# Four 32-column tiles on TensorE in an attention layer, with the denominators split by halves of the queries

**Trace summary.** The page is one execution under the profiler, slowest core; times in us unless marked ns, Lnnn a source line. Parts: engine busy times, 40 slices in busy tenths (PEclk is TensorE's granted clock), DMA queues, the critical chain, the costliest instruction groups (busy, mean ns, idle before and its releaser), DMA issues.

```text
span 585.2 us, 12565 instructions; the slowest of 8 cores (581.6 to 585.2 us)
## 1 busy us (share of the span) xinstructions
PE 531.9 (91%) x4545; PEld 245.2 (42%) x4545; DVE 248.9 (43%) x413; ACT 345.0 (59%) x473; POOL 177.6 (30%) x207
## 2 busy tenths in 40 slices
PE   0578999899899999999999999999999999999986
PEld 0334344444444444444444434444444444444443
DVE  2164344545443542433223245544345343444562
ACT  2524265666666766566676667666676665765151
POOL 4000144421222111100112125554535444333351
PEclk9999999999999999999999999999999999999999
DMA  8999700111105100100004566112222221120103
GB/s 184 182 213 175 125 1 2 39 38 37 36 6 106 37 26 12 37 1 2 2 2 58 88 123 94 55 55 73 73 73 73 73 73 53 57 74 37 72 1 144
DMA packets 18220, 38.25 MB, mean 65 GB/s; under 512 B 3417, under 2 KB 9585, under 8 KB 18161
## 3 DMA queue, kind: packets, MB, share of 16 engines
q1 hardware_dynamic: 7745, 26.84, 14.5%
q0 software_dynamic: 10416, 10.62, 13.4%
HBM read 39.68 MB, written 8.39 MB: 82 GB/s over the span
## 4 chain that ended last, share of the span: by engine, by line
PE 73%; ACT 7%; issue 6%; DMA 6%; DVE 5%; POOL 1%; ACTq 0%; DVEq 0%; SPq 0%; POOLq 0%
PE fb L592 35%; PE sc L670 12%; PE pv_o L688 8%; PE pv_d L692 8%; PE sc L595 4%; ACT p_sb L828 4%; DMA wv<-wqkv 4%; PE fb L595 2%; ACT xn_b L811 1%; DMA k_fm<-x 1%; DVE stats L717 1%; DMA x_in<-x 1%; DVE stats L718 1%; PE fb L641 1%; PE fb L639 1%
## 5 line engine op out<-in xcount | busy, mean ns | idle before, releaser
L828 ACT ACTIVATE p_sb<-sc 128x1024 bf16<-128x1024 f32 (+1 forms) x320 | 268.1, 891 | 130.0 <-PE sc L670 129.6
L563 POOL TENSOR_TENSOR p_sb<-p_sb,tri_sb 128x256 bf16<-128x256 bf16 x128 | 86.7, 689 | 305.1 <-ACT p_sb L828 304.2
L688 PE MATMUL pv_o<-p_sb,v_sb 128*64 128x512 bf16 (+3 forms) x640 | 111.5, 349 | 2.7 <-POOL p_sb L563 1.6
L692 PE MATMUL pv_d<-p_sb,ones 128*64 128x512 bf16 (+3 forms) x640 | 109.4, 347 | 0.0
L670 PE MATMUL sc<-qa,k_fm 64*128 64x512 bf16 (+3 forms) x640 | 91.8, 349 | 14.7 <-ACT p_sb L828 11.8
L592 PE MATMUL fb<-wv,xnt 128*64 128x512 bf16 x608 | 76.1, 383 | 1.3 <-DVE wq L789 0.9
L581 POOL TENSOR_TENSOR wq<-wq,bfn_bc 128x512 f32<-128x512 f32 x32 | 40.6, 1289 | 75.9 <-DVE xn_b L734 58.0
L592 PE MATMUL fb<-xnt,wk 128*64 128x512 bf16 x496 | 61.8, 383 | 0.9 <-DVE qa L767 0.9
L592 PE MATMUL fb<-xnt,wq 128*64 128x512 bf16 x496 | 60.9, 382 | 0.0
L670 PEld LDWEIGHTS sc<-qa,k_fm 64*128 64x128 bf16 x640 | 24.8, 93 | 77.2 <-issue 71.3
L688 PEld LDWEIGHTS pv_o<-p_sb,v_sb 128*64 128x64 bf16 x640 | 36.9, 110 | 34.5 <-issue 6.1
(11 more groups left out here) (78 smaller groups left out, 436.9 us busy)
## 6 DMA issues: line engine op xcount, KB each, us to landing
x_in<-x SPq DMA_DIRECT2D x22, 512.0 KB, 4.1
y<-wq SPq DMA_DIRECT2D x16, 512.0 KB, 2.7
xnt<-x SPq DMA_DIRECT2D x6, 512.0 KB, 3.7
k_fm<-x SPq DMA_DIRECT2D x4, 512.0 KB, 9.2
wq<-wqkv POOLq DMA_DIRECT2D x2, 1024.0 KB, 37.4
wk<-wqkv POOLq DMA_DIRECT2D x2, 1024.0 KB, 44.3
wq<-wffn POOLq DMA_DIRECT2D x1, 2048.0 KB, 17.5
wk<-wproj POOLq DMA_DIRECT2D x1, 2048.0 KB, 18.7
```

Of the source, the lines that this page charges most:

```text
L563: e.tensor_tensor(part, part, tri01[:].unsqueeze(1).broadcast_to((128, 2, 128)), ALU.mult).then_inc(s_mask, 1)
L688: e.matmul(pv_o[64 * hd:64 * hd + 64, off:512], v_sb[:, ki, (2 * p + hd) * 64:(2 * p + hd + 1) * 64], p_sb[:, n % P_BUFS, hd, off:512], st ...
L692: i = e.matmul(pv_d[64 * hd:64 * hd + 64, off:512], ones[:], p_sb[:, n % P_BUFS, hd, off:512], start=(ki == 0), stop=(ki == 4 * g + 3), ti ...
L828: e.activation(p_sb[:, n % P_BUFS, :, off:512], sc[:, n % 2, :, off:512], AF.Exp, bias=0.0, scale=0.125).then_inc(s_exp, 1)
```

**Timings so far.**

| what | value |
|---|---|
| time, median of 3 | 586.48 us |
| profiled execution, its own time | 586.77 us |
| span of its slowest core | 585.2 us |
| TensorE busy | 531.9 us (91%) |
| ScalarE busy | 345.0 us (59%) |
| VectorE busy | 248.9 us (43%) |
| GpSimd busy | 177.6 us (30%) |
| chain that ended last, by engine | PE 73%, ACT 7%, issue 6%, DMA 6%, DVE 5% |
| the same by line | dense L592 35%, scores L670 12%, value sums L688 8%, denominators L692 8% |
| TensorE's granted clock | 0.9 or more of full speed in all 40 slices |

**Task.**

```python
# x: (8, 2048, 1024), 16 heads of 64
h   = layernorm(x)
qkv = h @ Wqkv + bqkv                                  # Wqkv (1024, 3072)
att = softmax(causal(q @ k.T * 64 ** -0.5)) @ v        # per head
x   = x + (att @ Wproj + bproj)
h2  = layernorm(x)
x   = x + h2 @ W.T + b + (h2 @ V_r) @ C.T              # W (1024, 1024), V_r and C of rank 32
```

**Modification.** Dense chains between the attention steps and value sums go in four tiles of 32 columns, where they went in two of 64. The denominators go in four tiles as well: one for each head and each half (256) of the 512 queries, with 32 columns of ones; they are computed after every second batch for four key steps (`DS`, with a semaphore of its own), and the exponentials' buffers are freed by them. The reciprocals thus stand in a half-wide tile `r_h`, each in 32 rows, and eight transfers from SyncE's queue spread them over `r_sb`. The copy of the value sums `o_sb` has two buffers, and the product `NM` stands one batch later. To make room the bias `bpj_bc` takes the place of `bv_bc`.

```diff
@@ schedule
+    def sums(j):
+        g, p, b = batches[j]
+        for ki in (2 * b, 2 * b + 1):
+            steps.append(("PV", first[batches[j]] + ki % 2, g, p, ki))
+        if b % 2 == 1:
+            for ki in range(2 * b - 2, 2 * b + 2):
+                steps.append(("DS", first[batches[j]] + ki - 2 * b, g, p, ki))
+        if b == 2 * g + 1:
+            steps.append(("NE", NP * g + p, g, p))
...
         if j > 0:
-            g0, p0, b0 = batches[j - 1]
-            for ki in (2 * b0, 2 * b0 + 1):
-                steps.append(("PV", first[batches[j - 1]] + ki % 2, g0, p0, ki))
-            if b0 == 2 * g0 + 1:
-                steps.append(("NE", NP * g0 + p0, g0, p0))
-        if j > 1:
-            g0, p0, b0 = batches[j - 2]
-            if b0 == 2 * g0 + 1:
-                steps.append(("NM", NP * g0 + p0, g0, p0))
+            if j > 2 and batches[j - 3][2] == 2 * batches[j - 3][0] + 1:
+                g1, p1, _ = batches[j - 3]
+                steps.append(("NM", NP * g1 + p1, g1, p1))
+            sums(j - 1)
@@ sync_program
+                elif s[0] == "NE":
+                    m = s[1]
+                    sy.wait_ge(s_rd, m + 1)
+                    if m > 0:
+                        sy.wait_ge(s_ao, m)
+                    for row in range(0, 128, 32):
+                        for q in range(2):
+                            e.dma_start(out=r_sb[row:row + 32, 256 * q:256 * q + 256],
+                                        in_=r_h[row // 64 * 64 + 32 * q:row // 64 * 64 + 32 * q + 32, m % 2, :]).then_inc(d_rb, DMA16)
@@ tensor_program, dense chain
-                        for c in (0, 64):
-                            i = e.matmul(bank(n)[c:c + 64, :], lhsT(kc)[:, c:c + 64], rhs(kc), start=(kc == 0),
+                        for c in range(0, 128, 32):
+                            i = e.matmul(bank(n)[c:c + 32, :], lhsT(kc)[:, c:c + 32], rhs(kc), start=(kc == 0),
                                          stop=(kc == KC - 1), tile_position=(0, c), skip_group_check=True)
@@ tensor_program, sums
+                    for row in range(0, 128, 32):
+                        i = e.matmul(pv_o[row:row + 32, off:512], v_sb[:, ki, 128 * p + row:128 * p + row + 32],
+                                     p_sb[:, n % P_BUFS, row // 64, off:512], start=(ki == 0), stop=(ki == 4 * g + 3),
+                                     tile_position=(0, row), skip_group_check=True)
+                    i.then_inc(s_pv, 1)
+                elif s[0] == "DS":
...
                     for hd in range(2):
-                        e.matmul(pv_o[64 * hd:64 * hd + 64, off:512], v_sb[:, ki, (2 * p + hd) * 64:(2 * p + hd + 1) * 64],
...
-                    for hd in range(2):
-                        i = e.matmul(pv_d[64 * hd:64 * hd + 64, off:512], ones[:],
...
+                        for q in range(2):
+                            lo = max(off - 256 * q, 0)
+                            if lo < 256:
+                                row = 64 * hd + 32 * q
+                                i = e.matmul(pv_d[row:row + 32, lo:256], ones[:, 0:32], p_sb[:, n % P_BUFS, hd, 256 * q + lo:256 * q + 256],
+                                             start=(ki == 0), stop=(ki == 4 * g + 3), tile_position=(0, row), skip_group_check=True)
+                    i.then_inc(s_ds, 1)
@@ vector_program, NM
-                    dv.wait_ge(s_rd, m + 1)
-                    e.tensor_tensor(qa[:, p, g * 512:(g + 1) * 512], o_sb[:], r_sb[:], ALU.mult).then_inc(s_ao, 1)
+                    dv.wait_ge(d_rb, 8 * DMA16 * (m + 1))
+                    e.tensor_tensor(qa[:, p, g * 512:(g + 1) * 512], o_sb[:, m % 2, :], r_sb[:], ALU.mult).then_inc(s_ao, 1)
@@ scalar_program, NE
-                    e.activation(r_sb[:], pv_d[:], AF.Ln, bias=0.0, scale=1.0).then_inc(s_ld, 1)
+                    e.activation(r_h[:, m % 2, :], pv_d[:, 0:256], AF.Ln, bias=0.0, scale=1.0).then_inc(s_ld, 1)
```

More of the change, by code:

```diff
@@ L287, in schedule @@
             g0, p0, b0 = batches[j - 1]
-            for ki in (2 * b0, 2 * b0 + 1):
-                steps.append(("PV", first[batches[j - 1]] + ki % 2, g0, p0, ki))
-            if b0 == 2 * g0 + 1:
-                steps.append(("NE", NP * g0 + p0, g0, p0))
-        if j > 1:
-            g0, p0, b0 = batches[j - 2]
-            if b0 == 2 * g0 + 1:
-                steps.append(("NM", NP * g0 + p0, g0, p0))
+            if j > 2 and batches[j - 3][2] == 2 * batches[j - 3][0] + 1:
+                g1, p1, _ = batches[j - 3]
+                steps.append(("NM", NP * g1 + p1, g1, p1))
+            sums(j - 1)
+    sums(len(batches) - 1)
     g, p, b = batches[-1]
-    for ki in (2 * b, 2 * b + 1):
-        steps.append(("PV", first[batches[-1]] + ki % 2, g, p, ki))
-    steps.append(("NE", NP * g + p, g, p))
     steps.append(("NM", NP * g + p, g, p))
@@ L377, in build_nc @@
         bfn_bc = E(nc.sbuf_tensor("bfn_bc", [128, D], F32))
-        bpj_bc = E(nc.sbuf_tensor("bpj_bc", [128, D], F32))
-        o_sb = E(nc.sbuf_tensor("o_sb", [128, 512], F32))
+        o_sb = E(nc.sbuf_tensor("o_sb", [128, 2, 512], F32))
         r_sb = E(nc.sbuf_tensor("r_sb", [128, 512], F32))
+        r_h = E(nc.sbuf_tensor("r_h", [128, 2, 256], F32))
         tri01 = E(nc.sbuf_tensor("tri01_sb", [128, 128], BF16))
@@ L398, in build_nc @@
         fb = E(nc.psum_tensor("fb", [128, 2, 512], F32))
+        bpj_bc = bv_bc
         w_st = wq
@@ L423, in build_nc @@
         d_bp = E(nc.semaphore("d_bp"))
+        d_rb = E(nc.semaphore("d_rb"))
         d_vc = E(nc.semaphore("d_vc"))
@@ L431, in build_nc @@
         s_pv = E(nc.semaphore("s_pv"))
+        s_ds = E(nc.semaphore("s_ds"))
         s_const = E(nc.semaphore("s_const"))
@@ L535, in sync_program @@
                     e.dma_start(out=bfn_bc[:], in_=bffn_d.rearrange("(a b) -> a b", a=1).broadcast_to((128, D))).then_inc(d_bf, DMA16)
+                    sy.wait_ge(s_ue, evacuated("V", G - 1, 3, 1))
                     e.dma_start(out=bpj_bc[:], in_=bproj_d.rearrange("(a b) -> a b", a=1).broadcast_to((128, D))).then_inc(d_bp, DMA16)
+                elif s[0] == "NE":
[7 more added lines that the diff above has]
+                                        in_=r_h[row // 64 * 64 + 32 * q:row // 64 * 64 + 32 * q + 32, m % 2, :]).then_inc(d_rb, DMA16)
                 elif s[0] == "OUT":
@@ L681, in tensor_program @@
                     pe.wait_ge(s_ue, evacuated("V", ki // 4, ki % 4, p // 4))
+                    if ki == 0 and m > 0:
+                        pe.wait_ge(s_oe, m)
+                    for row in range(0, 128, 32):
[4 more added lines that the diff above has]
+                elif s[0] == "DS":
+                    _, n, g, p, ki = s
+                    off = 128 * max(0, ki - 4 * g)
+                    m = NP * g + p
                     if ki == 0:
@@ L684, in tensor_program @@
                         if m > 0:
-                            pe.wait_ge(s_oe, m)
                             pe.wait_ge(s_ld, m)
                     for hd in range(2):
-                        e.matmul(pv_o[64 * hd:64 * hd + 64, off:512], v_sb[:, ki, (2 * p + hd) * 64:(2 * p + hd + 1) * 64],
-                                 p_sb[:, n % P_BUFS, hd, off:512], start=(ki == 0), stop=(ki == 4 * g + 3),
-                                 tile_position=(0, 64 * hd), skip_group_check=True)
-                    for hd in range(2):
-                        i = e.matmul(pv_d[64 * hd:64 * hd + 64, off:512], ones[:],
-                                     p_sb[:, n % P_BUFS, hd, off:512], start=(ki == 0), stop=(ki == 4 * g + 3),
-                                     tile_position=(0, 64 * hd), skip_group_check=True)
-                    i.then_inc(s_pv, 1)
+                        for q in range(2):
[5 more added lines that the diff above has]
+                    i.then_inc(s_ds, 1)
         def vector_program(e):
@@ L737, in vector_program @@
                     dv.wait_ge(s_pv, last_step[m] + 1)
-                    if m > 0:
-                        dv.wait_ge(s_ao, m)
-                    e.tensor_copy(o_sb[:], pv_o[:]).then_inc(s_oe, 1)
+                    if m > 1:
+                        dv.wait_ge(s_ao, m - 1)
+                    e.tensor_copy(o_sb[:, m % 2, :], pv_o[:]).then_inc(s_oe, 1)
                 elif s[0] == "NM":
@@ L826, in scalar_program @@
                     if n >= P_BUFS:
-                        ac.wait_ge(s_pv, n - P_BUFS + 1)
+                        ac.wait_ge(s_ds, n - P_BUFS + 1)
                     e.activation(p_sb[:, n % P_BUFS, :, off:512], sc[:, n % 2, :, off:512], AF.Exp, bias=0.0, scale=0.125).then_inc(s_exp, 1)
@@ L830, in scalar_program @@
                     m = s[1]
-                    ac.wait_ge(s_pv, last_step[m] + 1)
-                    if m > 0:
-                        ac.wait_ge(s_ao, m)
-                    e.activation(r_sb[:], pv_d[:], AF.Ln, bias=0.0, scale=1.0).then_inc(s_ld, 1)
+                    ac.wait_ge(s_ds, last_step[m] + 1)
+                    if m > 1:
```

(4 more changed lines are left out.)

**Forecast.** TensorE's summed work was taken to bound the kernel from about 60 to 520 us. 586.5 - 25 + 3.6 = 565, and 2 us for doubled instructions, gave 567 us, 8 in 10 between 556 and 599 us.

**After the run.** Run time went up by 6.7%.

The changed kernel took 626.39 us (median), the kernel before 587.54 us beside it: a ratio of 1.0674, 95% interval 1.062 to 1.0727. The forecast was 567 us. One of the four runs of the kernel before took 624.76 us in a slower state of the chip, and the ratio leaves it out.

What follows compares the result with a forecast made beforehand.

Steps and rivals of the forecast that it cites:

- The step that failed: Reciprocals' transfers before the product: covered by the double-buffered sums and the later product, save 2 us behind the last pair.
- Four 32-column tiles run side by side at full rate: Attention and dense chains on TensorE: four tiles run side by side as two do, though no trace showed four.
- a full key step of denominators: Denominators on TensorE: 0.11 us per full step, where a pair of 512 queries took 0.21; 224 full steps.
- the same dense work: Dense chains on TensorE: same columns in twice as many instructions, expected to stay at 1.85 us per 16 matmuls before.
- The strongest rival in the forecast: Weight loads only two at a time: 0.22 us per group of four, about 598 us; slower by over 2% given 0.25.
- The allowance of 1.6 us for short value sums: Value sums of 128 queries: four short matmuls may take 0.11 instead of 0.06 us, 32 x 0.05 = 1.6 us.
- 25 us off TensorE's work: Denominators on TensorE: 224 x 0.105 + 32 x 0.05 = 25 us saved, which should come off the end.

**Why the prediction was wrong.**

**The main cause.** The change took TensorE's work down as intended, but put eight small transfers between the reciprocals and the product that needs them. VectorE waits for them in its order, ahead of the evacuations and copies that free TensorE's banks, and on the slowest core this wait came to 89.2 us. With the product alone freed from it, and all transfers still running, the kernel took 574.7 us in place of 626.4: the wait cost 51.7 us. TensorE's own waits for VectorE fell from 36.4 to 9.7 us with it.

**The step that failed** was that the transfers are covered by the doubled sum buffers and the product that stands one batch later, save 2 us behind the last pair. The forecast gave the transfers no duration at all. One issue takes SyncE 0.58 us (median), an undisturbed row of eight about 4.9 us with the gaps between, and a transfer lands 1.9 us after its issue (median): together 6.8 us. With the product freed from the transfers it started 4.8 us after the reciprocal (median), so they could not fit. With one `r_sb` the next pair's issues also wait for this pair's product. Among the first 512 queries that ring set the pace, 7.9 us per pair in place of 6.4 with the product freed (means of the first six). Behind the last pair, where the forecast allowed 2 us, VectorE stood still for 6.9. Two transfers with the same bytes and the same wait took 579.6 us, and VectorE's wait fell to 18.7 us: the number of issues was the size that mattered.

The Trainium skill's page "SBUF — State Buffer" (section "The DMA setup-cost knee") says that every transfer pays a roughly fixed 2 us, mostly for completion. The 1.9 us to landing agree; here the eight issues before it weigh more.

**The clock was about a third of the loss, and the forecast had none of it.** On the slowest core 54.4 us of the span go when the product is freed. In the changed kernel TensorE stood still for 96.0 us of its span, and for 60.7 without the wait: 35.3 us of gaps. The other 19.1 us are the same 7681 matmuls, busy for 531.1 us at a mean granted clock of 0.954 and for 512.0 at 0.990 without the wait. Scaled by the two clocks, 512.0 us make 512.0 x 0.990 / 0.954 = 531.3. After a stretch in which TensorE worked for 4.74 of 10 us, its granted clock stood at 0.50 of full speed for 20 us. Narrow tiles alone do not draw the clock down: put into the kernel before without the transfers, they ran at a clock of 0.994 or more (587.5 us), and the changed kernel without the wait at 0.989 or more. The transfers with tiles of 64 columns brought dips back (0.972 to 0.987, 622.8 us). Those dips were shallower than the changed kernel's (0.947 to 0.977); whether narrow tiles add to a dip that gaps have begun stays open.

**What was right.** Four 32-column tiles run side by side at full rate: a full key step of denominators fell from 0.21 to 0.11 us, and the same dense work kept its 1.84 us. The Trainium skill's page "TensorEngine Tiling (Array Packing)" (section "Theoretical Speedup") gives up to 4x for 32 columns or fewer. The trace agrees: four tiles of 512 columns take 0.22 us, and so does one matmul of the whole width (32 of them took 6.92 us in the kernel before). The strongest rival in the forecast, weight loads going only two at a time, did not occur: 16 loads of 100 ns and their matmuls fit into 0.44 us. The allowance of 1.6 us for short value sums wasn't needed either (those of 256 and 128 queries together took 0.17 us before and after).

**The size of the gain.** The forecast took 25 us off TensorE's work and expected all of it to come off the end, since TensorE hardly stood still. Without the wait TensorE is busy 531.9 - 512.0 = 19.9 us less; its clock of 0.990 on that core, estimated as 1% of 512, takes some 5 us of the rest. Of the 19.9, 585.2 - 572.7 = 12.5 us reach the span; the other 7.4 us turned into gaps. They stand before the scores, whose idle time (last number group, the kernel before and then the kernel without the wait) goes from 14.7 to 22.4 us, for the exponentials and the evacuated keys:

```profile
L670 PE MATMUL sc<-qa,k_fm 64*128 64x512 bf16 (+3 forms) x640 | 91.8, 349 | 14.7 <-ACT p_sb L828 11.8 <-DVE k_fm L767 2.5
...
L691 PE MATMUL sc<-qa,k_fm 64*128 64x512 bf16 (+3 forms) x640 | 93.4, 349 | 22.4 <-ACT p_sb L861 15.9 <-DVE k_fm L800 6.3
```

So even with no wait for the transfers the kernel gains 2.0%, not the 3.3% of the forecast (567 after 586.5 us).

**What to carry to other kernels.**

Transfers that spread a result over more rows have to be priced from the first issue to the last landing, and every issue in their row on one queue counts: eight of 32 KB cost 6.8 us, two with the same bytes about half (1.1 + 2.1 us). Before work is moved behind a transfer, look at what stands behind the waiting instruction in its engine's order; here VectorE's product held back the evacuations and copies of the banks that TensorE needed. And where gaps open in TensorE, count the loss twice: the gap itself, and the slower clock in the matmuls that follow it (here 35.3 and 19.1 us).

**What the runs showed of the hardware.**

- A small transfer between two places on chip keeps SyncE's queue for 0.58 us (median of 256; 0.51 at least, 2.06 at most), and an undisturbed row of eight for 4.9 us. It has landed 1.9 us after its issue (median), but 7.16 us after where a load of 2 MB from another queue was under way (DMA busy 0.70 to 0.91).
- Weight loads of 32 columns take about 100 ns each, hardly shorter than the 110 ns of 64 columns. Yet more than two go beside each other and beside matmuls, so that 16 matmuls of 256 columns, each with its own load, take 0.44 us, 27 ns each.
- In a stretch at a granted clock of 0.50 the page's busy share reads 10 of 10 us, as it does in the next at 0.91, while four score matmuls of 512 columns take 1.04 us in the one and 0.60 at full clock in the other.
